# A software-pipelined transformer kernel: other places for its stages, and no counter instructions ahead of VectorE's and GpSimd's own results

## The edit

The tables of ticks and the lags and paces get other numbers, which changes the order of stages in all five programs. Every own_wait(), with its two semaphores, is left out: 16 places, 13 of them on VectorE and 3 on GpSimd. The waits of link() stay. What each stage computes is the same. The core of the diff:

```diff
-X_IN = 1
-SETUP_PE = 276
-SETUP_ACT = 305
-SETUP_DVE = 275
-HALVE = 785
+X_IN = 2
+SETUP_PE = 208
+SETUP_ACT = 342
+SETUP_DVE = 324
+HALVE = 762
 SHARED_AT = 94
-ROUTED_AT = 208
-S_PACE = 10
-R_PACE = [21, 21, 12, 14, 11]
-GELU_LAG = 4
-DOWN_LAG = 18
+ROUTED_AT = 207
+S_PACE = 13
+R_PACE = [21, 21, 12, 14, 8]
+GELU_LAG = 3
+DOWN_LAG = 22
...
-X_LEAD = 25
-W_LEAD = 81
-SCATTER_START = 41
-SCATTER_PACE = 1
-FETCH_LAG = 16
+X_LEAD = 39
+W_LEAD = 49
+SCATTER_START = 79
+SCATTER_PACE = 2
+FETCH_LAG = 22
 FETCH_PACE = 11
-ADD_LAG = 1
+ADD_LAG = 5
...
 DVE_AT = dict(
-    stats_a0=1, norm_a0=42, gated0=87, gated1=210, shift_a=219, sum_a=220, combine=264, stats_a1=271, norm_a1=313,
-    query_bias0=322, query_sum0=326, query_scale0=329, first_keys0=363, query_bias1=365, query_sum1=377,
-    first_indices0=378, query_scale1=379, drop_keys0=382, next_keys0=387, next_indices0=392, found0=406,
-    first_keys1=411, query_bias2=412, first_indices1=422, query_sum2=427, drop_keys1=431, query_scale2=437,
-    next_keys1=438, next_indices1=440, found1=444, first_pairs0=452, next_pairs0=474, weigh0=491, first_pairs1=518,
-    first_keys2=568, hot0=582, first_indices2=585, next_pairs1=603, weigh1=604, own_blocks0=646, drop_keys2=703,
-    hot1=708, next_keys2=708, next_indices2=716, found2=718, own_blocks1=721, first_pairs2=723, next_pairs2=743,
-    weigh2=746, hot2=811, own_blocks2=839, add_experts=846, stats_b0=849, norm_b0=855, add_positions=870,
-    shift_b=882, sum_b=886, add_attended=899, stats_b1=906, norm_b1=925, shift_logits=961, gate_probs=981,
-    picks=983, tile_counts=990, places=995, gates=1059, weight_rows=1075, pair_weights=1146)
+    stats_a0=27, norm_a0=77, gated0=87, gated1=133, shift_a=165, sum_a=181, combine=242, stats_a1=283, norm_a1=286,
+    query_bias0=298, query_sum0=298, query_scale0=335, first_keys0=365, query_bias1=374, query_sum1=388,
+    first_indices0=393, query_scale1=393, drop_keys0=402, next_keys0=403, next_indices0=410, found0=422,
+    query_bias2=423, first_keys1=425, query_sum2=428, first_pairs0=433, query_scale2=445, first_indices1=456,
+    next_pairs0=461, drop_keys1=464, next_keys1=479, weigh0=480, next_indices1=483, found1=553, first_keys2=566,
+    hot0=574, first_pairs1=582, next_pairs1=588, weigh1=600, own_blocks0=613, first_indices2=617, drop_keys2=642,
+    hot1=655, next_keys2=671, next_indices2=679, found2=686, own_blocks1=690, first_pairs2=706, next_pairs2=724,
+    weigh2=732, hot2=786, own_blocks2=788, add_experts=832, stats_b0=845, norm_b0=854, add_positions=871,
+    shift_b=895, sum_b=898, add_attended=950, stats_b1=956, norm_b1=959, shift_logits=976, gate_probs=994,
+    picks=1002, tile_counts=1035, places=1053, gates=1053, weight_rows=1063, pair_weights=1346)
...
-            def own_wait():
-
-                dve.sem_inc(v_met, 1)
-
...
             def first_indices(g, s):
                 n, r = SUBS[s][1], (3 * g + s) % 2
-                own_wait()
                 for c in range(2 * H):
                     ins = dve.max_index(idx[0:n, c, 0:8], top[0:n, c, 0:8], sc[0:n, r, c, :])
                 link(ins)
```

More of the change, by code:

```diff
@@ L100 @@
-ACT_AT = dict(
[L101 to L108, removed]
@@ L109 @@
-DVE_AT = dict(
-    stats_a0=1, norm_a0=42, gated0=87, gated1=210, shift_a=219, sum_a=220, combine=264, stats_a1=271, norm_a1=313,
-    query_bias0=322, query_sum0=326, query_scale0=329, first_keys0=363, query_bias1=365, query_sum1=377,
-    first_indices0=378, query_scale1=379, drop_keys0=382, next_keys0=387, next_indices0=392, found0=406,
-    first_keys1=411, query_bias2=412, first_indices1=422, query_sum2=427, drop_keys1=431, query_scale2=437,
-    next_keys1=438, next_indices1=440, found1=444, first_pairs0=452, next_pairs0=474, weigh0=491, first_pairs1=518,
-    first_keys2=568, hot0=582, first_indices2=585, next_pairs1=603, weigh1=604, own_blocks0=646, drop_keys2=703,
-    hot1=708, next_keys2=708, next_indices2=716, found2=718, own_blocks1=721, first_pairs2=723, next_pairs2=743,
-    weigh2=746, hot2=811, own_blocks2=839, add_experts=846, stats_b0=849, norm_b0=855, add_positions=870,
-    shift_b=882, sum_b=886, add_attended=899, stats_b1=906, norm_b1=925, shift_logits=961, gate_probs=981,
-    picks=983, tile_counts=990, places=995, gates=1059, weight_rows=1075, pair_weights=1146)
+    patch0=-6, patch1=-3, product=18, ln_in_a0=27, ln_back_a0=70, gated00=73, gated01=90, gated10=139, gated11=141,
@@ new lines @@
+    score_row=163, values_a=167, scores_a=181, turn_probs_a=211, att_a=211, gate0=227, gate1=248, ln_in_a1=275,
+    ln_back_a1=292, queries0=302, inputs0=303, turn_queries0=342, squares0=357, keys00=363, keys01=367, inputs1=368,
+    queries1=369, inputs2=375, inputs3=384, inputs4=388, turn_queries1=393, squares1=404, keys10=410, inputs5=410,
+    keys11=422, queries2=430, inputs6=435, turn_queries2=462, inputs7=464, squares2=470, keys20=489, keys21=520,
+    cells0=524, slots0=546, sums0=607, cells1=650, slots1=652, sums1=706, cells2=772, slots2=778, sums2=825, up=837,
@@ new lines @@
+    ln_in_b0=840, ln_back_b0=868, project0=876, project1=879, scores_b=883, values_b=884, turn_probs_b=920,
+    att_b=947, ln_in_b1=960, ln_back_b1=994, logits=1002, count=1036, ranks=1038, pick=1057, turn_comb=1086)
+ACT_AT = dict(
+    pieces0=-10, pieces1=14, embedded=22, normed_a0=56, gated00=64, gated01=103, gated10=136, gated11=139,
+    score_row=160, values_a=169, exps_a=187, prob_turned_a=206, attended=212, gate0=227, gate1=236, normed_a1=285,
+    query_squares0=326, turned_queries0=350, half_squares0=351, inputs0=354, key_scores00=359, key_scores01=363,
+    inputs1=366, inputs2=367, query_squares1=368, inputs3=372, turned_queries1=392, inputs4=392, half_squares1=399,
+    inputs5=406, key_scores10=413, key_scores11=417, query_squares2=428, inputs6=460, turned_queries2=464,
+    half_squares2=468, inputs7=474, cell_exps0=477, key_scores20=487, key_scores21=524, cells_turned0=532,
+    cell_exps1=612, cells_turned1=655, cell_exps2=719, cells_turned2=772, projected0=865, projected1=866,
+    exps_b=893, values_b=912, prob_turned_b=927, normed_b1=989, gate_exps0=1013, gate_exps1=1038, comb_turned=1096)
@@ L120 @@
 POOL_AT = dict(
-    ln_a0=28, probs_a=215, ln_a1=271, query_norm0=303, half_norms0=370, query_norm1=378, mask0=379, half_norms1=394,
-    candidates0=419, query_norm2=455, mask1=471, candidates1=480, half_norms2=503, weights0=512, weights1=585,
-    candidates2=711, weights2=743, ln_b0=855, probs_b=890, ln_b1=923)
+    ln_a0=50, probs_a=177, ln_a1=259, query_norm0=321, query_norm1=376, half_norms0=383, mask0=385, candidates0=434,
+    query_norm2=441, half_norms1=452, mask1=478, weights0=495, candidates1=556, weights1=608, half_norms2=656,
@@ L126, in due @@
+    candidates2=694, weights2=737, ln_b0=855, probs_b=908, ln_b1=973)
 def due(at, tick):
@@ L390, in build @@
         v_link, p_link = sem("v_link"), sem("p_link")
-        v_met, p_met = sem("v_met"), sem("p_met")
         xt_done, xt_copied, tok_mm = sem("xt_done"), sem("xt_copied"), sem("tok_mm")
@@ L1037, in link @@
                 pool.wait_ge(p_link, links[0])
-            def own_wait():
-                pool.sem_inc(p_met, 1)
             def halve_shared():
```

## The program it belongs to

```python
h = tok(x)                                   # patches @ W.T + b            -> (32, 92, 128)
h = h + L0_attn(layernorm(h))                # two highway layers, attention with relu scores, two gates
h = h + L0_ffn(layernorm(h))                 # product-key memory: 8 heads, top 16 of 64 keys in two halves,
                                             # top 16 of the pair sums, softmax, 16 experts per head and token
h = h + L1_attn(layernorm(h))                # softmax attention with positions added
h = h + L1_ffn(layernorm(h))                 # 2 shared experts, and the top 4 of 16 routed experts, 128-512-128
```

## Baseline

| | before |
|---|---|
| median time | 1475.68 us |
| profiled execution, its time | 1470.79 us |
| profiled execution, span | 1468.7 us |
| granted TensorE clock, mean | 0.82 |
| TensorE busy | 1097.2 us (75%) |
| VectorE busy | 1034.7 us (70%) |
| GpSimd busy | 706.2 us (48%) |
| ScalarE busy | 615.1 us (42%) |
| chain that ended last | VectorE 38%, TensorE 25%, GpSimd 15%, issue 11%, DMA 6%, ScalarE 4% |

### One profiled run, no edit

The page is one execution under the profiler, slowest core; times in us unless marked ns, Lnnn a source line. Parts: engine busy times, 40 slices in busy tenths (PEclk is TensorE's granted clock), DMA queues, the critical chain, the costliest instruction groups (busy, mean ns, idle before and its releaser), DMA issues.

```text
span 1468.7 us, 25444 instructions
## 1 busy us (share of the span) xinstructions
PE 1097.2 (75%) x7659; PEld 898.3 (61%) x7659; DVE 1034.7 (70%) x6127; ACT 615.1 (42%) x1517; POOL 706.2 (48%) x839
## 2 busy tenths in 40 slices
PE   3655677587667887888767878978877879889882
PEld 1333444464445766776656657766757779878782
DVE  2259967996898769977897699869787688743000
ACT  1122113241423445555443355545435457646451
POOL 1034024302456356135577763237477757566733
PEclk8556557685758898998797989998788989999987
DMA  4400000000003224322214432233135544666682
GB/s 120 143 0 12 1 1 1 11 2 1 1 12 118 73 73 117 112 88 73 80 53 134 121 96 69 95 116 109 37 91 165 168 143 147 213 194 214 198 277 81
DMA packets 96657, 137.94 MB, mean 94 GB/s; under 512 B 9285, under 2 KB 71176, under 8 KB 96520
## 3 DMA queue, kind: packets, MB, share of 16 engines
q0 software_dynamic: 30336, 100.85, 22.0%
q1 hardware_dynamic: 66184, 35.47, 8.5%
HBM read 112.76 MB, written 23.53 MB: 93 GB/s over the span
## 4 chain that ended last, share of the span: by engine, by line
DVE 38%; PE 25%; POOL 15%; issue 11%; DMA 6%; ACT 4%; SPq 1%; DVEq 0%; POOLq 0%; ACTq 0%
PE bank L572 22%; POOL xs_dram L1133 5%; PE bank L576 4%; DVE idx L1561 3%; POOL gbuf L1119 3%; DVE top L1554 3%; DVE idx L1582 2%; POOL wbuf L1143 2%; DVE sc L1568 2%; DVE hot L1644 2%; DVE hot L1651 2%; DVE otile L1791 2%; DMA xin<-in_x_dram 2%; DVE cand L1614 2%; DVE cand L1603 2%
## 5 line engine op out<-in xcount | busy, mean ns | idle before, releaser
L1339 ACT ACTIVATE hid<-bank,wbuf 128x128 f32<-128x128 f32 x672 | 191.8, 370 | 122.5 <-PE bank L572 121.7
L1143 POOL DMA_INDIRECT wbuf<-in_c_experts_dram,wrow x168 | 176.0, 1048 | 71.1 <-PE bank L572 36.2
L572 PE MATMUL bank<-wbuf,hid 128*128 128x128 f32 x1344 | 198.7, 295 | 15.1 <-ACT hid L1339 11.2
L572 PEld LDWEIGHTS bank<-wbuf,hid 128*128 128x128 f32 x1344 | 180.4, 207 | 34.3 <-ACT hid L1339 26.2
L572 PE MATMUL bank<-xTs,wbuf 128*128 128x128 f32 x1344 | 194.8, 292 | 6.8 <-DMA wbuf<-in_c_experts_dram,wrow 4.9
L572 PEld LDWEIGHTS bank<-xTs,wbuf 128*128 128x128 f32 x1344 | 180.4, 207 | 12.3 <-issue 7.1
L1119 POOL DMA_INDIRECT gbuf<-ys_dram,slot x96 | 95.7, 997 | 50.0 <-issue 40.4
L1133 POOL DMA_INDIRECT xs_dram<-xtok,slot x96 | 100.9, 1052 | 36.3 <-issue 27.7
L1791 DVE SCALAR_TENSOR_TENSOR otile<-gbuf,wk,otile 128x128 f32<-128x128 f32 (+1 forms) x96 | 30.0, 367 | 112.7 <-DMA gbuf<-ys_dram,slot 111.9
L1108 POOL TENSOR_TENSOR cw_<-cw_,zr 128x432 f32<-128x432 f32 (+1 forms) x24 | 30.6, 1276 | 148.0 <-DVE zr L1626 147.9
L576 PE MATMUL bank<-ident,qc 128*128 128x128 f32 (+1 forms) x96 | 21.8, 370 | 86.0 <-DVE qc L1546 86.0
(11 more groups left out here) (256 smaller groups left out, 2740.9 us busy)
## 6 DMA issues: line engine op xcount, KB each, us to landing
xbuf<-xs_dram SPq DMA_DIRECT2D x39, 256.0 KB, 4.1
ys_dram<-ybuf SPq DMA_DIRECT2D x39, 256.0 KB, 3.6
xs_dram<-gbuf SPq DMA_DIRECT2D x2, 2432.0 KB, 15.9
xin<-in_x_dram SPq DMA_DIRECT2D x8, 372.0 KB
wbuf<-in_c_experts_dram,wrow POOLq DMA_INDIRECT x168, 4.8
xs_dram<-xtok,slot POOLq DMA_INDIRECT x96
gbuf<-ys_dram,slot POOLq DMA_INDIRECT x96
w<-in_L_ffn_se_w_dram SPq DMA_DIRECT2D x2, 512.0 KB
```

The lines of the kernel that those rows point to most:

```text
L572: return pe.matmul(o, lhsT, rhs, start=start, stop=stop)
L1143: pool.indirect_dma_start(wbuf[:, r % RING, :], None, a["c_experts"], bass.IndirectOffsetOnAxis(wrow[:, bl % 2, t:t + 1], 0)).then_inc(w_i ...
L1339: ins = ae.activation(hid[:, k % 3, f, 0:n], UP[k % 2][:, 128 * f:128 * f + n], ACT.Gelu, bias=bias)
```

## Measured

Change in run time: -4.2%.

| | before | after |
|---|---|---|
| median time | 1474.04 us (4 runs, 1468.92 to 1482.78) | 1411.2 us (4 runs, 1407.9 to 1414.12) |
| ratio | | 0.9582, 95% interval 0.9545 to 0.962 |
| span of the profiled execution | 1468.7 us | 1408.7 us |
| granted TensorE clock, mean | 0.82 | 0.836 |
| TensorE busy | 1097.2 us | 1074.5 us |

A forecast was written before the change was run, and what follows sets the result against it. The prediction found no engine full in the steady part, VectorE nearest its limit and idling through stage order. From 1475.7 us it took 5 for counter instructions and 14 for covered waits: about 1457 us, range 1430 to 1482.

The forecast's parts named there:

- the counter instructions: VectorE's counter instructions go while the plain waits stay: 8 us of some 14 us idle removable, 5 us on the path.
- better covered waits: New stage order covers VectorE's waits before add_attended and the slot reads; half of 32 us returns elsewhere, about 14 us won.
- VectorE's busy time as given: Steady part, one group's 147 us: VectorE computes for 122.53 us; its roughly 24 us idle come from the stage order.
- only change place: VectorE's 51.0 us before add_experts: query stages behind own_blocks2 hide the product but no longer the sums own_blocks2 needs.
- The wait before add_attended: VectorE's 14.3 us wait on a TensorE product, to be covered by many stages between sum_b and add_attended.
- The 18.3 us before the slot reads: VectorE's wait, most of it to be covered by about 3 us more work ahead of hot0.
- The way to the other side: own_blocks2's wait costs 6 us in 8 groups, product unhidden, later routing delays last block: about 1500 us; slower by over 1%: 0.14.

## Looking back

### Why the prediction was right about the direction and wrong about the size

The prediction took 1475.7 us, minus 5 for the counter instructions, minus 14 for better covered waits, and gave 1457 us with a range of 1430 to 1482. The kernel takes 1411.2 us, outside the range. The direction held. The main cause of the 63 us is the new order of the stages: with all counter instructions put back into it the kernel took 1421.5 us, so the order alone is worth 50 us and the counter instructions the rest. The largest part of the order's gain that was measured by itself is a product on GpSimd that no longer stands beside an instruction of VectorE.

- **GpSimd's mask product no longer stands beside VectorE's query scaling: 24 us. The prediction had no term for it, and this is the step that failed first.** It read VectorE's busy time as given (122.53 us in 147) and looked for the gain only in its idle time. But 34.7 us of that engine's busy time over the whole kernel were a wait inside an instruction: the scaling's mean was 2139 ns before and is 692 ns now. With only a short stage of GpSimd put between the query norm, for which the scaling waits, and the mask product, the old kernel took 1446.9 us instead of 1471.1; with one of the two products put back beside the scaling, the changed kernel took 1429.9 instead of 1411.2. The groups of before held the sign: two instructions of VectorE with the same shape, 128x512 f32, at means of 688 and 2139 ns.
- **The waits before add_experts (the sum of the experts' product into the stream) "only change place": this step, a gain of zero, doesn't hold for the changed kernel as it stands.** The prediction reasoned that the query stages, moved so that they hide this product, no longer hide the sums that own_blocks2, the stage ahead of the product, waits for. In the traces the wait before add_experts fell from 51.0 to 18.5 us and the one before own_blocks2 rose from 3.3 to 27.2 us, so by the sum of idle time it looks nearly true: 8.6 us. But the sum isn't the price. With own_blocks2 put back behind the query stages, the changed kernel took 1438.5 us, 27 us more. That run kept TensorE's new order, in which the product stands ahead of the turn of the next queries, so that the queries came to be turned 6.2 to 9.2 us after they were ready, against 0.06 us in the kernel before; the 27 us are the price of the two together. In the old order, with the counter instructions out and the mask product moved, the stages moved as the prediction describes gave nothing clear of the noise (1438.8 against 1439.8 us): of the 43.5 us that left, 14.9 came back before own_blocks2 and 17.1 one stage later, where TensorE turned the new sums only behind a product that waits for ScalarE. That this one change of place on TensorE makes a difference is read from two timelines (3.04 against 0.64 us before the statistics) and wasn't run alone. So what the filled place by itself gives the changed kernel stays open.
- **The counter instructions: right in mechanism, off in size.** 8 us were called removable and 5 of them on the path. Left out alone they gave 11.0 us in the old order; put back they cost 10.3 in the new one. The idle time before the second replacement went from 3.5 to 0.8 us, before the aggregation from 4.9 to 1.1, and similar at two more stages, together 11 us: more was removable than the 8 us, and within the noise of some 4 us nearly all of it was on the path.
- **Of the two covered waits one was read rightly, and their worth wasn't tested.** The wait before add_attended fell from 14.3 to 3.0 us, as foreseen. The 18.3 us before the slot reads were put down to the first sub-tile, hot0, which was to get more work ahead of it; the trace of before has none of them there. Three, of 3.4 to 4.2 us, stood before the second sub-tile's and went; 6.8 us stood before the last one of the last group, and 6.5 are still there. In all 18.3 became 9.2. Others grew, such as 11.4 to 27.8 us before the logits' copy. No run moved these alone.
- **The way to the other side, 1500 us, did not come.** It named the wait for own_blocks2, at 6 us in each of 8 groups, and routing that is placed later and holds up the last block's tiles. That wait is 27.2 us in all, about 3 us a group. The old order with the counter instructions out, the mask product moved, and the scatters and the counts at their new places took 1498.6 us, near that figure but by another way: the tiles of the first three blocks came late, TensorE stood up to 25.8 us for them and held up the attention scores behind them, while the stretch behind the last group stayed at 167.7 us.

The old order without the counter instructions and with the mask product moved takes 1439.8 us; some 28 us are left to the rest of the new order. They weren't shared out further. Put into the old order, one part of the rest gave 1 us and another cost 59; with the expert stream's old paces and lags the new order took 1479.9 us, 69 us more, as TensorE then waited 50.9 instead of 8.7 us ahead of the down products. The sum of single effects is not the effect of a whole order.

### What to carry to other kernels

Before reading idle time, compare the mean durations of instructions of one engine that have the same shape; where one takes three times as long, look what another engine runs beside it, because that time can perhaps be won by a move of one stage on the other engine. A stage moved into a gap pays only if what comes behind the gap can go ahead too: read the consumer's engine as well as the waiting one. The same holds for an experiment: a stage put back on one engine alone, with the other engine's order left new, measures a third arrangement and not the old one. Where every engine runs in order, a pace, a lag or a place judged in a foreign order says little: new places that are part of the faster kernel cost 59 us in the old one.

### What the runs showed of the hardware

**A held VectorE instruction.** A VectorE tensor_tensor with both inputs in SBUF, beside a GpSimd tensor_tensor of 3.29 us, ended 0.55 or 0.56 us after the GpSimd one every time and is shown as busy all along, 1.81 to 4.42 us instead of 0.69. The one that started 0.57 us ahead of the product (1201.17 against 1201.74) was held as well. The query bias, of the same shape but with one input in PSUM, had a mean of 688 ns; it never ran beside a mask product, so whether it would be held isn't shown here. The Trainium skill, "SBUF — State Buffer", section "Who interferes with whom", says that a VectorE instruction with two SBUF inputs contends with a GpSimd instruction that reads SBUF; for the mask product this trace agrees, 16 times of 16.

**Not every GpSimd instruction holds it.** A GpSimd product of 112x432 elements held VectorE too: in the kernel before, beside it (1.87 us), a sum of 128x368 with both inputs in SBUF took 1.13 us instead of 0.54, in 5 of 8 groups. A power of 128x16 elements, which also reads SBUF, did not. The timeline of after:

```profile
650.96 2.93 POOL L1077 TENSOR_TENSOR inv<-inv,nhalf 128x16 f32<-128x16 f32 x1
651.63 0.69 DVE L1532 TENSOR_TENSOR qc<-qc,qr 128x512 f32<-128x512 f32 x1
```

The scaling ran its usual 0.69 us inside the 2.93 us of the power; 13 of the 24 scalings after the change lie beside such a power, and none takes over 694 ns. The Trainium skill, "SBUF — State Buffer", section "SBUF: two separate sides", says that whichever of a VectorE instruction with two SBUF inputs and a GpSimd one starts first gets the shared pair of ports for the whole instruction. The power, which started first, does not fit that here, nor does the scaling that by its record started 0.57 us ahead of the mask product and was held; the measurement decides. The two products that held VectorE have 1472 and 432 elements in each partition and the power has 16, but it is another operation as well; which of the two makes the difference wasn't tested. For this kernel it means that the stage with the power could stand between query_norm and the mask product without holding the scaling itself.

**A counter instruction cost about 0.11 us at a place where it stands behind a short producer.** With nothing but the counter instructions left out, the idle time before the second replacement went from 3.5 us over 24 passes (0.146 us each) to 0.8 us (0.033 us each).
